# A decoder block's routing rows: a group's two row scatters set apart on GpSimd

### What is the reference?

```python
x = x + self_attention(layernorm(x))             # 16 heads of 8, rotary, causal
x = x + cross(layernorm(x), ctx_1024)            # linear cross attention, inner norm, gain, bias
x = x + ffn(layernorm(x))                        # 8 experts, 128 -> 512 -> 128

def ffn(t):                                      # each token goes to one expert
    assign = argmax(t @ centroids.T, axis=1)
    alpha = sigmoid(t @ centroids.T)[assign]
    y = t + relu(norm(t) @ w1[assign].T + b1[assign]) @ w2[assign].T + b2[assign]
    return alpha * y + (1 - alpha) * t
```

### What was edited?

The function that issues both scatters of a group takes the tile's number j and issues one. In the rounds x1's norm of another group stands between the two; among the blocks a block's output stands between them. The waits ahead of the first scatter are as before, and the second has none of its own.

```diff
-            def scatter_rows(g):
-
-                wait(po, po_r, g.n, "mr")
-                wait(po, ac_r, g.n, "neg")
-                wait(po, dv_r, g.n, "al")
-                wait(po, dv_r, g.n, "si")
-                for j in range(J):
-                    v.indirect_dma_start(
-                        out=rows, out_offset=bass.IndirectOffsetOnAxis(ap=sli[g.par][:, j:j + 1], axis=0),
-                        in_=pay[g.par][:, j, :], in_offset=None).then_inc(d_s[g.par], 16)
+            def scatter_rows(g, j):
+
+                if j == 0:
+                    wait(po, po_r, g.n, "mr")
+                    wait(po, ac_r, g.n, "neg")
+                    wait(po, dv_r, g.n, "al")
+                    wait(po, dv_r, g.n, "si")
+                v.indirect_dma_start(
+                    out=rows, out_offset=bass.IndirectOffsetOnAxis(ap=sli[g.par][:, j:j + 1], axis=0),
+                    in_=pay[g.par][:, j, :], in_offset=None).then_inc(d_s[g.par], 16)
 
             def one(g):
                 stage(g, 4, divide)
                 stage(g, 6, std_y)
                 stage(g, 3, max_low)
                 stage(g, 0, std_x)
-                stage(g, 7, scatter_rows)
+                stage(g, 7, scatter_rows, 0)
                 stage(g, 4, std_x1)
+                stage(g, 7, scatter_rows, 1)
                 stage(g, 6, std_x2)
                 stage(g, 5, gain)
                 stage(g, 1, rotated)
...
                 if c == 26:
-                    scatter_rows(g31)
+                    scatter_rows(g31, 0)
+                if c == 27:
+                    scatter_rows(g31, 1)
                 scatter(Block(c))
```

More of the change, by code:

```diff
@@ L2033, in _ @@
                 if c == 1:
-                    scatter_rows(g28)
+                    scatter_rows(g28, 0)
+                if c == 2:
+                    scatter_rows(g28, 1)
                 if c == 3:
@@ L2046, in _ @@
                 if c == 9:
-                    scatter_rows(g29)
+                    scatter_rows(g29, 0)
+                if c == 10:
+                    scatter_rows(g29, 1)
                 if c == 11:
@@ L2059, in _ @@
                 if c == 20:
-                    scatter_rows(g30)
+                    scatter_rows(g30, 0)
+                if c == 21:
+                    scatter_rows(g30, 1)
                 if c == 22:
```

### Where does the old version spend its time?

The page is one execution under the profiler, slowest core; times in us unless marked ns, Lnnn a source line. Parts: engine busy times, 40 slices in busy tenths (PEclk is TensorE's granted clock), DMA queues, the critical chain, the costliest instruction groups (busy, mean ns, idle before and its releaser), DMA issues.

```text
span 604.5 us, 24915 instructions
## 1 busy us (share of the span) xinstructions
PE 545.0 (90%) x7951; PEld 420.7 (70%) x7951; DVE 503.1 (83%) x1794; ACT 452.0 (75%) x1230; POOL 426.0 (70%) x820
## 2 busy tenths in 40 slices
PE   3799999999999999999999999998888988999995
PEld 2457666666666666666666666665677977999894
DVE  2997999999999999999999899998666676777673
ACT  2866777787787877877778777776776776999893
POOL 3344688888888888888888888877656565454553
PEclk9999999999999999999999999999899899899998
DMA  6420111222112322123211111102111222322220
GB/s 174 56 76 29 29 38 43 80 79 57 55 56 65 93 61 56 54 61 87 72 39 39 40 60 50 30 20 59 35 51 56 55 62 70 87 72 66 56 58 14
DMA packets 55183, 35.35 MB, mean 58 GB/s; under 512 B 14977, under 2 KB 50434, under 8 KB 55057
## 3 DMA queue, kind: packets, MB, share of 16 engines
q1 hardware_dynamic: 50160, 24.44, 15.7%
q0 software_dynamic: 4320, 8.66, 4.3%
q10 hardware_dynamic: 576, 0.66, 0.4%
HBM read 24.46 MB, written 9.74 MB: 57 GB/s over the span
## 4 chain that ended last, share of the span: by engine, by line
PE 73%; ACT 8%; issue 7%; DVE 7%; SPq 1%; DMA 1%; DVEq 1%; POOL 1%; ACTq 0%; POOLq 0%; another core or an unknown queue 0%
PE side L945 9%; PE quad L732 8%; PE side L746 6%; PE quad L694 5%; PE quad L727 5%; PE side L807 4%; PE quad L930 4%; ACT prob L1059 4%; PE side L930 4%; PE side L665 3%; PE side L843 3%; PE side L675 3%; PE quad L686 3%; PE side L777 2%; PE side L656 2%
## 5 line engine op out<-in xcount | busy, mean ns | idle before, releaser
L2023 POOL DMA_INDIRECT out<-yo,rb x71 | 70.2, 989 | 73.6 <-DVE yo L1765 46.6
L1059 ACT ACTIVATE prob<-quad 128x1024 f32<-128x1024 f32 x64 | 62.1, 1021 | 39.1 <-PE quad L732 39.1
L945 PE MATMUL side<-w,hT 128*128 x568 | 79.4, 284 | 7.1 <-DVE hT L1558 3.3
L1043 ACT ACTIVATE ex<-qk,cf 128x512 f32<-128x512 f32 x128 | 81.9, 713 | 0.0
L1405 DVE TENSOR_REDUCE mx<-quad 128x16 f32<-128x1024 f32 x64 | 75.0, 1214 | 6.3 <-PE quad L694 5.6
L945 PEld LDWEIGHTS side<-w,hT 128*128 128x128 f32 x568 | 71.8, 198 | 9.5 <-issue 9.1
L1991 POOL DMA_INDIRECT expert_rows<-pay,sli x64 | 65.2, 1019 | 17.8 <-issue 16.1
L746 PE MATMUL side<-prob,vau 128*32 128x64 f32 x2048 | 41.9, 222 | 16.0 <-ACT prob L1059 13.5
L746 PEld LDWEIGHTS side<-prob,vau 128*32 128x32 f32 x2048 | 32.1, 109 | 23.7 <-ACT prob L1059 18.2
L1548 DVE TENSOR_SCALAR xh<-rb 128x128 f32<-128x128 f32 x71 | 25.1, 354 | 26.1 <-issue 24.3
L1156 ACT COPY w1b<-w 128x512 f32 x71 | 43.6, 615 | 0.0
(11 more groups left out here) (270 smaller groups left out, 1613.8 us busy)
## 6 DMA issues: line engine op xcount, KB each, us to landing
rb<-expert_rows SPq DMA_DIRECT2D x71, 68.0 KB
xin<-in_x SPq DMA_DIRECT2D x32, 128.0 KB, 2.4
cin<-in_ctx SPq DMA_DIRECT2D x32, 128.0 KB, 3.2
xr<-in_x SPq DMA_DIRECT2D x32, 128.0 KB, 2.2
w<-in_w1t SPq DMA_DIRECT2D x8, 256.0 KB, 3.7
w<-in_w2t SPq DMA_DIRECT2D x8, 256.0 KB, 3.4
out<-yo,rb POOLq DMA_INDIRECT x71
expert_rows<-pay,sli POOLq DMA_INDIRECT x64
```

Source lines behind the costliest of these rows:

```text
L945: last = mm(YB[u][:, 0:D], hT[u][:, c, :], w2[:, bass.ds(e, 1), c, :], start=c == 0, stop=c == FC - 1)
L1043: act(ex[g.par][:, i, :, :].rearrange("p a t -> p (a t)"), qk[g.par][:, :, :].rearrange("p a t -> p (a t)"), ACT.Copy, scale=own4[:, i:i + ...
L1059: act(prob[g.par][:, 2 * h_:2 * h_ + 2, :], quad[:, 2 * h_:2 * h_ + 2, :], ACT.Exp).then_inc(*ac_a.done(f"e{h_}"))
L2023: v.indirect_dma_start(out=o_rows, out_offset=bass.IndirectOffsetOnAxis(ap=number, axis=0), in_=yo[b.c % 4][:, :], in_offset=None, bounds_ ...
```

### What were the times without the change?

| | |
|---|---|
| time, median of 3 runs | 605.82 us (605.36 to 607.35) |
| the profiled execution | 606.3 us, span 604.5 us |
| TensorE matmuls busy | 545.0 us, 90% |
| VectorE busy | 503.1 us, 83% |
| ScalarE busy | 452.0 us, 75% |
| GpSimd busy | 426.0 us, 70% |
| row scatters (L1991) | x64, 65.2 us, mean 1019 ns, idle before 17.8 us |
| output scatters (L2023) | x71, 70.2 us, mean 989 ns, idle before 73.6 us |
| chain that ended last | PE 73%; ACT 8%; issue 7%; DVE 7%; POOL 1% |

### What happened to the run time?

Slower: a run takes 2.7% more time than it did.

The changed kernel took 624.1 us (median of ten executions, 619.83 to 625.11) against 606.11 us for the kernel before in the same comparison. The ratio is 1.027, with a 95% interval of 1.0243 to 1.0297. The medians are 18.0 us apart and the means 16.4 us (622.9 and 606.5 us), because the ten executions of the changed kernel fall into two groups, 619.8 to 621.0 and 624.0 to 625.1 us. The profiled execution took 622.28 us, its span is 620.5 us.

What follows compares the result with a forecast made beforehand. A loop through mv_T, GpSimd's norm to std_y, mt and L708 was to bound the rounds: 13.03 us against 12.71, about 0.3 us more in some 24 rounds, 7 us on 605.5 us; 612.5 us expected, between 606.5 and 617.5.

Steps and rivals of the forecast that it cites:

- GpSimd would idle behind the first scatter until mv_T: In the rounds, GpSimd waits for VectorE's statistics mv_T after the first scatter ends at about 207.2 us, about 1.2 us idle.
- its later work would come some 1.2 us late: GpSimd's work behind x1's norm comes up to 1.26 us later, against some 0.43 us of slack ahead of mt.
- a loop of 13.03 us, 0.3 us over the round: Loop from mv_T through GpSimd's norm, std_y, mt and L708 to the next mv_T: 13.03 us against 12.71 us.
- its last leg: From std_y's power to mv_T: mt 0.3 us, hand-over to L708 0.1 us, L708 to mv_T's end 3.08 us.
- mv_T's hand-over: Loop term in the rounds: handing mv_T from VectorE to GpSimd takes about 0.15 us.
- GpSimd's part: Loop terms: 8.14 us from the norm's start to the end of std_y's power, plus 1.26 us for the moved scatter.
- The 0.1 us from mt to L708: Loop term in the rounds: the hand-over from mt to TensorE's matmul L708 takes 0.1 us.
- 24 rounds would pay 0.3 us, 7 us in all: Some 24 of the 28 rounds that scatter each lose about 0.3 us, 7 us together.
- The last four: Rounds outside the sum: only some 24 of the 28 that scatter were counted as paying.
- VectorE and TensorE might shift so that mv_T comes earlier: Rival in the rounds: the idle stretch fits in 0.9 us of slack, time stays 605.5 us; chance within 0.3%: 0.13.
- the order among the blocks moves nothing: Among the blocks GpSimd waits 2.50 us behind the last scatter pair, so an order changed by 1.3 us moves nothing.
- nothing urgent waits for the norm: In the rounds, an earlier start of x1's norm on GpSimd brings no gain.

### Why was the prediction right in direction and wrong in size?

The main cause of the added time (16.0 us between the profiled spans, 18.0 us between the medians): the second scatter, put behind x1's norm, lengthened a loop between GpSimd and VectorE from under to over the length of a round. In that loop GpSimd waits for VectorE's statistics mv_T, computes x1's norm and, further on, std_y's power; VectorE needs that power for its sum x2_sum (L1488), and computes the next mv_T only behind that sum. In the changed kernel the loop is 0.19 us from the end of mv_T (215.12 us) to the norm (215.31 us), 9.34 us of GpSimd from the norm (202.07 us) to the end of std_y's power (211.41 us), 0.20 us to VectorE's x2_sum (211.61 us), and 3.51 us of VectorE to the next mv_T. That is 13.24 us, exactly the distance of two norms, and both receivers had been idle and were released by it (GpSimd after 1.44 us and VectorE after 0.43 us). With GpSimd's 8.14 us of before in place of 9.34 us, the same path sums to 12.04 us, 0.67 us inside the 12.71 us round. Two runs show it: with the scatters set apart by x's norm and x1's norm behind both, the time was 607.6 us against 607.86 us for the kernel before; with the change's order and 0.7 us of other GpSimd work moved into the idle stretch, it was 611.94 us.

Most of what that second run still loses (0.8%) lies on another path: its rounds were bound through TensorE, where a stretch of matmuls (L746) that follows a scatter's start took 0.69 to 0.82 us, in place of 0.58 us in the run with the scatters set apart.

The Trainium skill (Perfetto Trace Analysis, Per-engine timelines, DVE / Act Engine Instruction) lets a semaphore update reach the other engines only after the end that the profiler reports. The trace agrees for mv_T, which VectorE hands over: the norm starts 0.19 us behind its reported end.

- **That GpSimd would idle behind the first scatter until mv_T, and that its later work would come some 1.2 us late: right.** In the round read, the idle time is 1.44 us, and the path from the norm to std_y's power grew by 9.34 - 8.14 = 1.20 us.
- **That this closes a loop of 13.03 us, 0.3 us over the round: that a loop closes held; the step that failed is its last leg.** The sum was led through mt and L708, 0.3 + 0.1 + 3.08 = 3.48 us from the power to mv_T. It closes through x2_sum, 0.20 + 3.51 = 3.71 us. VectorE does that sum ahead of the one that waits for L708 (L1416), and before the change it idled ahead of the latter (11.1 us in 22 rounds), which hid that the leg through x2_sum is the longer one. In the changed kernel it waited 11.0 us for the power and 1.0 us for L708. With 0.04 us more for mv_T's hand-over (put at 0.15 us, where the trace before had 208.41 to 208.60 us) and 0.06 us less for GpSimd's part, the loop is 13.24 us: 0.53 us over, not 0.3. The 0.1 us from mt to L708 stood in no row before; the changed kernel has 0.11 us. A run that put mt ahead of std_y had to be faster if L708 closed the loop; it took 645.5 us, as the power came later and VectorE waited for it.
- **That 24 rounds would pay 0.3 us, 7 us in all: too low twice.** The rounds paid 16.2 us. 22 rounds paid 0.50 us each, 10.96 us, and the first with scatters 0.75 us. The last four, put at nothing in the sum without a reason, paid 4.48 us. There VectorE builds the block table between x2_sum and the sum that waits for L708, so the table lengthens the same loop. In three of these rounds the second of the two sums starts 0.62, 0.72 and 1.14 us later behind the first than in a round without the table. Added to 13.25 us that gives 13.87, 13.97 and 14.39 us; the norms stand 13.87, 14.04 and 14.41 us apart.
- **That VectorE and TensorE might shift so that mv_T comes earlier (given a small chance): they did not.** mv_T hangs on the power that comes late. GpSimd waited 53.9 us in all for mv_T ahead of the norm, against 12.9 us before.
- **That the order among the blocks moves nothing: right.** The split among the blocks alone took 607.1 us against 607.86 us, 0.9988 with an interval of 0.9968 to 1.0007.
- **That nothing urgent waits for the norm, so that an earlier start brings no gain: not put to the test.** The norm became late, not early; ScalarE waited 19.6 us in all for it, against 1.1 us before.

What stays open: why L746 is slower where a scatter starts just ahead of it, and why the timed executions of the changed kernel fall into two groups, 619.8 to 621.0 us and 624.0 to 625.1 us, so that the median's 18 us exceed the 16.0 us of the two profiled spans.

### What carries over to other kernels?

Before work is moved behind a wait on an in-order engine, follow the waiting engine's output back to the producer of that wait: if the two form a loop, sum it by legs with its hand-overs from engine to engine (0.19 and 0.20 us here) and compare it with the round; one scatter of 1.2 us turned 12.04 us into 13.24 us against a round of 12.71 us. Take the first instruction of the producer that needs the loop's output, in its own order, as the closing leg; idle time further down that engine makes a later entry look longer than it is. Time in which an engine would have to wait for an input is not saved by taking away the work that filled it: put something there whose inputs are ready.

### What did the hardware show that was not expected?

The gap ahead of a scatter with four waits was 0.18 us behind an instruction of 0.71 us in the kernel before, but 0.61 us behind one of 0.19 us when both scatters stood behind the norm; in the changed kernel the second scatter, which has no waits, had 0.17 us behind that same short instruction.

TensorE's second stretch of L746 (32 small matmuls) took 0.58 to 0.59 us to the next instruction in every round between 100 and 370 us of the kernel before, and of three variants whose scatters start elsewhere. In the changed kernel and in two variants, where a scatter starts within 0.2 us of the first stretch's start, the second took 0.68 to 0.82 us in all rounds but one (0.59 us). That the scatter is the reason is not shown.

In a variant whose second scatter stands still later in GpSimd's round, ScalarE had to wait for it to land before it could write into the same buffer. In 17 of 22 rounds between 100 and 390 us it went on 2.41 to 2.43 us after the scatter's start, some 1.3 us after the end of the scatter's 1.08 us on GpSimd; in the other five it was 2.6 to 3.5 us after the start. The Trainium skill (DMA: Bandwidth & Descriptors, Anatomy of one DMA — SWDGE (gpsimd) path) gives such a DMA a fixed cost of about 2.0 us, most of it until the write is confirmed; the trace is near it, with 2.4 us in most rounds.
